# Early-fusion block on one core: the first two norms of a step made two steps ahead, in units 8 to 11 of the last stage

## The chip, the cores and the metric

The kernel runs on one core of a Trainium2 chip. The metric is the time of one execution on the device in microseconds, as the median of the runs. The engines are TensorE (PE: matmuls and transposes; PEld is its weight loading), VectorE (DVE), ScalarE (ACT), GpSimd (POOL) and SyncE (SP, which here issues DMAs). Each engine works through its own queue in order; they wait for each other by semaphores.

## The reference

16 images, each of 36 patch tokens and 77 text tokens (113 rows of 192 features), go through a patch embedding, an attention with memory, a mixture of experts, a grouped attention, and last a block that this case is about. Cut to its core (`h` is the sum so far, `x` its layernorm, which the caller makes):

```python
h = h + _L1_ffn_ref(_layernorm(h, axis=-1), ...)

def _forward(x, ...):
    e = _gelu(_ln(x, r_ln_g, r_ln_b) @ r_in_w.T + r_in_b)      # router features
    ...                                                        # logits -> two hard bits a token
    xa = _ln(x, ln1_g, ln1_b)
    q, k, v = ...                                              # 12 heads of 16
    s = softmax(einsum('bhqd,bhkd->bhqk', q, k) / sqrt(16))
    h = x + bits[:, :, 0:1] * (einsum(s, v) @ wo.T + bo)
    xf = _ln(h, ln2_g, ln2_b)
    ff = _gelu(xf @ fc1_w.T + fc1_b) @ fc2_w.T + fc2_b
    out = h + bits[:, :, 1:2] * ff
    ...                                                        # + low-rank term chosen by the bits
```

Two norms stand at the start of each image's work, one behind the other: the caller's layernorm of `h` (its result is `x`), and the plain part of the block's own norm of `x` (its result is `z`, which both the router's and the attention's scale and shift start from).

## The kernel before

The last stage (`ffn1_phase`) treats the 16 images in four steps of G = 4 images. All rows lie in SBUF in `H` (113 partitions, 16 images of 192). A step's body has 12 units, one for each attention head. Every engine's program is written by hand as `lead`, `body(0)`, a hardware loop over `body(1)` and `body(2)`, `body(3)` and `tail` (function `steps`). The order of each engine's queue is the order of the calls in its `body`.

In body `it`, three steps' work is woven together. The attention of step `it` runs over the units: PE makes the scores of two heads at every even unit, two units ahead (`AHEAD` = 2; in unit 10 these are the first two heads of the next step); DVE takes maximum and difference (`softmax_in`, two instructions, L2553 and L2557, written at unit n for head n + 2, which in units 10 and 11 is head 0 and 1 of the next step); ACT makes the exp; PE turns the result (`turn`) and multiplies by the values (`values`, L2220), and `back` (L2230) turns the outputs. PE can issue the scores of a pair of heads only when DVE has read the two score banks before (`units.free`).

The late part of step `it - 1` (`late_...`: output projection, second residual, MLP, low-rank term) is hung on the units: `late_hh` in unit 1, the statistics of `f_hh` in unit 2, `late_mlp` in units 7 and 8, `late_u` in 9, `late_down` in 10, `late_d` in 11, and `late_up` behind the last unit. PE's `late_up` (L1363 on `work`) needs the copies that DVE's `late_d` makes (L2640, L2641) and the one that ACT makes.

The early part of step `it + 1` (`pre_...`) starts with the two norms. On DVE, `stat` (L2513, L2517: four bn_stats and four bn_aggr) makes mean and variance; POOL's `power` (L2455, L2457) adds epsilon and raises to -1/2; DVE's `norm` (L2523, four tensor_scalar) subtracts and scales. The first norm is `stat(it + 1, 0, rows)` in unit 0 and `pre_x` in unit 2, from `H` to `xnext` (the tile `e_x`); the second is `pre_stat` in unit 3 and `pre_z` in unit 4, from `e_x` to `e_z`. PE turns `e_z` in unit 5 (`pre_z`), and the router and the next step's q, k and v follow. POOL copies `e_x` on to `xmid` and from there to `x` (`keep_mid`, `keep_last`), and adds `f_hh` to `H` (`out`, L2477), which waits for `late_mlp` of unit 8. Body 3 has no next step, and so none of the two norms. Step 0's two norms are made in the stage before.

Of the kernel before, what the change touches and what calls it, by code (L numbers as in the profile page):

```python
# [27 lines left out]
STEPS = B // G  # L28
# [108 lines left out]
class X:  # L137

    rows = 128
# [9 lines left out]
    last = halves * half - rows  # L149
# [1926 lines left out]
def ffn1_phase(nc, dram, S):  # L2076
# [8 lines left out]
    with ExitStack() as ctx:  # L2085
# [361 lines left out]
        @block.gpsimd  # L2447
        def _(pool):
            credit(pool, *rstd_ok, xmid_ok, xlast_ok, hx_ok)

            def power(it, i):

                pool.wait_ge(*done(mean_ok[i], it, 2 * G - 1))
                settle(pool, S)
                nc.gpsimd.tensor_scalar(veps[:, i, :], mv[:, i, :, 1], 1.0, EPS, ALU.mult, ALU.add).then_inc(rstd_ok[i].sem, 1)  # L2455
                pool.wait_ge(*done(rstd_ok[i], it, 0))
                nc.gpsimd.tensor_tensor(rstd[:, i, :], veps[:, i, :], S.mhalf[0:N, 0:G], ALU.pow).then_inc(rstd_ok[i].sem, 1)  # L2457

            def keep_mid(it):

                pool.wait_ge(*done(xlast_ok, it, -1))
                pool.wait_ge(*done(x_ok, it, G - 1))
                settle(pool, S)
                nc.gpsimd.tensor_copy(xmid[:], xnext[:]).then_inc(xmid_ok.sem, 1)

            def keep_last(it):

                pool.wait_ge(*done(hh_ok, it, -1))
                pool.wait_ge(*done(xmid_ok, it, 0))
                settle(pool, S)  # L2470
                nc.gpsimd.tensor_copy(x[:], xmid[:]).then_inc(xlast_ok.sem, 1)

            def out(it):

                pool.wait_ge(*done(out_ok, it, G - 1))
                hg = rows(it)
                nc.gpsimd.tensor_tensor(hg, hg, hh[:], ALU.add).then_inc(hx_ok.sem, 1)  # L2477

            def lead():

                credit(pool, rstd_ok[0], rstd_ok[1])
                keep_mid(0)

            def body(it, first, last):
                if not last:
                    power(it + 1, 0)
                if not first:
                    power(it - 1, 2)
                if not last:
                    power(it + 1, 1)  # L2490
                keep_last(it)
                if not last:
                    keep_mid(it + 1)
                if not first:
                    out(it - 1)

            def tail(it):
                power(it, 2)
                out(it)

            steps(pool, lead, body, tail)

        @block.vector
        def _(dve):
# [26 lines left out]
                return tiles.bank(n)[0:N, 0:2 * D].rearrange("p (g n) -> p g n", g=2)  # L2531


            def pre_x(it):

                dve.wait_ge(*done(xmid_ok, it, -1))
                norm(it, 0, rows(it), xnext, x_ok)

            def pre_stat(it):
                dve.wait_ge(*done(x_ok, it, G - 1))  # L2540
# [114 lines left out]
                    softmax_in(0, n)  # L2655

            def body(it, first, last):
                for n in range(NU):
                    if n + AHEAD < NU or not last:
                        softmax_in(*unit(it, n + AHEAD))  # L2660
                    if n in (5, 9):
                        divide(it, n // 4 - 1)
                    if n == 0 and not first:
                        late_o(it - 1)
                    if n == 0 and not last:
                        stat(it + 1, 0, rows(it + 1))
                    if n == 1 and not first:
                        late_hh(it - 1)
                    if n == 2 and not first:
                        stat(it - 1, 2, hh)  # L2670
                    if n == 2 and not last:
                        pre_x(it + 1)
                    if n == 3 and not last:
                        pre_stat(it + 1)
                    if n == 3 and not first:
                        late_y(it - 1)
                    if n == 4 and not first:
                        late_y_copy(it - 1)
                    if n == 4 and not last:
                        pre_z(it + 1)  # L2680
                    if n == 5 and not last:
                        pre_z_copy(it + 1)
                    if n == 6 and not last:
                        pre_mean(it + 1)
                    if n == 7 and not last:
                        pre_k(it + 1, 0)
                    if n == 7 and not first:
                        late_mlp(it - 1, 0)
                    if n == 8 and not last:
                        pre_k(it + 1, 1)  # L2690
                    if n == 8 and not first:
                        late_mlp(it - 1, 1)
                    if n == 9 and not first:
                        late_u(it - 1)
                    if n == 10 and not last:
                        pre_k(it + 1, 2)
                    if n == 10 and not first:
                        late_down(it - 1)
                    if n == 11 and not first:
                        late_d(it - 1)  # L2700

# [195 lines left out]
```

## Time and profile before

| | us |
|---|---|
| runs shown, median (lowest to highest) | 981.94 (981.36 to 992.75) |
| profiled execution | 989.29 |
| its span, first to last instruction | 987.6 |
| PE busy in the span | 809.7 (82%) |
| DVE busy | 495.7 (50%) |
| POOL busy | 365.1 (37%) |
| ACT busy | 306.8 (31%) |

A group of rows below is one view. In a timeline a row is one instruction, or several like ones in a row, of one engine: its start in us from the span's start, its length in us, the engine and the line of the program, what it writes and from what, the shapes, and their number; in brackets stands how long the engine was idle before it and which instruction ended that. Longer than one instruction's time is a group's time from the first start to the last end. In the view by windows each row is a stretch from one time to another, with each engine's busy time (and number of instructions), and PEclk, the TensorE clock that was granted, as a share of full speed (1.00 is 2.4 GHz, 0.50 is 1.2 GHz).

### The profile page before, as it was taken

To read this page: it belongs to the slowest core of one execution; us is meant where nothing else is said; L and a number is where in the kernel's file an instruction comes from. 1 tells how busy PE (TensorE), PEld (TensorE's weight loads), DVE (VectorE), ACT (ScalarE), POOL (GpSimd) and SP (SyncE) were. 2 spreads that over 40 slices of the span, in tenths; PEclk is the share of its full clock that TensorE was granted. 3 is DMA by queue.
4 is the path that set the end of the run, shared out by engine and by line. 5 is a ranking of instruction groups with operands and counts; after the bars stand their busy time and mean duration, and the time that the engine had idled before them with its cause. 6 is when DMAs were issued, how large, how long until landed. Compare 5 with 4: busy or idle time off the path is not lost.

```text
span 987.6 us, 14813 instructions
## 1 busy us (share of the span) xinstructions
PE 809.7 (82%) x4860; PEld 580.6 (59%) x4860; DVE 495.7 (50%) x1223; ACT 306.8 (31%) x571; POOL 365.1 (37%) x233
## 2 busy tenths in 40 slices
PE   7988872189899999988979788779799899878572
PEld 4665662056667777756767574554646656656351
DVE  4355654524634445748675864363724643533210
ACT  1121421023333333323423337244342253342200
POOL 3015888786810387668786100010200010000000
PEclk9687765579999999987969898959689689989795
DMA  8821113334542344452111000000000000000000
GB/s 234 261 79 47 35 29 72 74 75 117 121 122 82 89 116 111 107 154 62 32 31 27 1 1 1 1 1 1 2 0 2 14 0 0 12 3 1 14 0 15
DMA packets 81395, 52.96 MB, mean 54 GB/s; under 512 B 42942, under 2 KB 76719, under 8 KB 80305
## 3 DMA queue, kind: packets, MB, share of 16 engines
q1 hardware_dynamic: 25026, 28.25, 9.9%
q0 software_dynamic: 40960, 11.98, 6.7%
q10 hardware_dynamic: 15344, 11.87, 4.2%
q8 instruction: 39, 0.64, 0.3%
q14 instruction: 26, 0.21, 0.1%
HBM read 29.53 MB, written 21.69 MB: 52 GB/s over the span
## 4 chain that ended last, share of the span: by engine, by line
PE 64%; DVE 12%; POOL 11%; issue 6%; ACT 3%; DMA 1%; SPq 0%; DVEq 0%; ACTq 0%; POOLq 0%
PE ex_up L1138 6%; PE ex_up L1139 6%; POOL xs_scratch L209 5%; POOL work L220 4%; PE ps L2267 3%; PE ps L2198 3%; PE ex_yp L1161 3%; PE ex_yp L1162 3%; PE ps L1347 2%; PE ps L1354 2%; PE ps L1352 2%; PE ps L1628 2%; PE ps L2207 2%; PE ps L1353 2%; PE a_ps L389 1%
## 5 line engine op out<-in xcount | busy, mean ns | idle before, releaser
L220 POOL DMA_INDIRECT work<-ys_scratch,place x64 | 153.2, 2393 | 88.9 <-DMA ys_scratch<-ex_yb 58.3
L209 POOL DMA_INDIRECT xs_scratch<-e_t,e_routed x64 | 153.1, 2392 | 43.8 <-issue 30.2
L1239 DVE TENSOR_SCALAR ex_bb<-ex_up 128x384 f32<-128x384 f32 x44 | 24.6, 558 | 119.9 <-PE ex_up L1139 88.5
L1138 PE MATMUL ex_up<-e_wa,ex_x 128*128 x176 | 76.7, 518 | 8.1 <-issue 5.3
L1139 PE MATMUL ex_up<-e_wb,e_ex_x 65*128 x176 | 74.7, 506 | 0.0
L2477 POOL TENSOR_TENSOR H<-H,f_hh 113x768 f32 (+1 forms) x4 | 7.2, 1807 | 144.7 <-DVE f_hh L2620 144.7
L2455 POOL TENSOR_SCALAR f_veps<-f_mv 113x4 f32<-113x4 f32 x10 | 1.9, 195 | 147.8 <-DVE f_mv L2517 147.8
L2403 ACT ACTIVATE f_pT<-ps 113x452 f32<-113x452 f32 x48 | 26.2, 547 | 82.0 <-PE ps L2207 81.8
L1139 PEld LDWEIGHTS ex_up<-e_wb,e_ex_x 65*128 65x128 f32 x176 | 35.1, 200 | 25.4 <-issue 3.4
L1196 ACT ACTIVATE ex_sg<-ex_up 128x384 f32<-128x384 f32 x44 | 21.6, 492 | 86.4 <-PE ex_up L1139 79.4
L1138 PEld LDWEIGHTS ex_up<-e_wa,ex_x 128*128 128x128 f32 x176 | 31.2, 196 | 26.3 <-issue 13.7
L2198 PE MATMUL ps<-f_k,f_q 16*113 16x113 f32 x384 | 32.2, 318 | 14.8 <-DVE f_p L2557 13.8
L1161 PE MATMUL ex_yp<-e_wa,ex_a 128*128 x176 | 43.2, 326 | 0.8 <-ACT ex_yb L1203 0.8
L1162 PE MATMUL ex_yp<-e_wb,e_ex_a 65*128 x176 | 43.0, 325 | 0.0
L2207 PE MATMUL ps<-ident,f_p 113*113 113x113 f32 x192 | 38.3, 334 | 3.6 <-ACT f_pT L2403 3.6
L2198 PEld LDWEIGHTS ps<-f_k,f_q 16*113 16x113 f32 x384 | 27.2, 218 | 20.3 <-DVE f_p L2557 13.5
L1121 PE MATMUL ex_xt<-ident,ex_xb 128*128 128x128 f32 x88 | 22.6, 282 | 18.4 <-DMA ex_xb<-xs_scratch 18.4
L2378 ACT ACTIVATE f_p<-f_p 113x452 f32<-113x452 f32 x48 | 27.7, 577 | 31.4 <-DVE f_p L2557 31.0
L2620 DVE SCALAR_TENSOR_TENSOR f_hh<-ps,f_bits,f_hh 113x192 f32<-113x192 f32 x16 | 5.9, 413 | 62.6 <-PE ps L2267 62.6
L2207 PEld LDWEIGHTS ps<-ident,f_p 113*113 113x113 f32 x192 | 29.7, 226 | 12.5 <-issue 10.9
L1203 ACT ACTIVATE ex_yb<-ex_yp 128x384 f32<-128x384 f32 x44 | 21.6, 491 | 47.7 <-issue 29.1
L2553 DVE TENSOR_REDUCE f_mx<-ps 113x4 f32<-113x452 f32 x48 | 29.9, 623 | 12.4 <-PE ps L2198 11.4
(372 smaller groups left out, 1954.4 us busy)
## 6 DMA issues: line engine op xcount, KB each, us to landing
ex_xb<-xs_scratch SPq DMA_DIRECT2D x88, 96.0 KB
ys_scratch<-ex_yb ACTq DMA_DIRECT2D x44, 192.0 KB
e_wa<-in_wa SPq DMA_DIRECT2D x4, 1152.0 KB
xs_scratch<-e_zeros SPq DMA_DIRECT2D x46, 96.0 KB
e_wb<-in_wb SPq DMA_DIRECT2D x4, 576.0 KB
e_wa<-in_patches SPq DMA_DIRECT2D x4, 432.0 KB, 9.3
xs_scratch<-e_zeros ACTq DMA_DIRECT2D x16, 96.0 KB
out<-H SPq DMA_DIRECT2D x4, 339.0 KB
```

Of the source, the lines that this page charges most:

```text
L209: nc.gpsimd.indirect_dma_start(out=dram.xs, out_offset=bass.IndirectOffsetOnAxis(ap=S.pos[:, j, k:k + 1], axis=0), in_=S.t[:, j, :], in_of ...
L220: nc.gpsimd.indirect_dma_start(out=S.yk[:, it % 2, j, k, :], out_offset=None, in_=dram.ys[it // X.steps], in_offset=bass.IndirectOffsetOnA ...
L1138: mm(o, x1[:, p % 3, t], S.wa[:, bass.ds(w, 2 * I)], start=True, stop=False)
L1139: m = mm(o, x2[:, p % 3, t], S.wb[:, bass.ds(w, 2 * I)], start=False, stop=True)
L1161: mm(o, a1[:, p % 2, t], S.wa[:, bass.ds(w, D)], start=True, stop=False)
L1162: m = mm(o, a2[:, p % 2, t], S.wb[:, bass.ds(w, D)], start=False, stop=True)
L2198: m = mm(units.bank(h)[0:N, s], q[r:r + HD, h // HQ, s], k[r:r + HD, h // HQ, s], start=True, stop=True, tile_position=(r, 0))
L2207: m = nc.tensor.transpose(PT[0:N, j * N:(j + 1) * N], p[:, n % (AHEAD + 1), j, :], S.ident[0:N, 0:N])
L2267: m = mm(o, ff[:, f, j * N:(j + 1) * N], S.fc2[:, f, :], start=False, stop=(f == KF - 1))
L2378: cp(pp, pp, ACT.Exp, scale=float(HD) ** -0.5).then_inc(exp_ok.sem, 1)
L2403: cp(pT[:, n % 5, :, :], PT[0:N, 0:GN], ACT.Copy).then_inc(pt_out.sem, 1)
L2553: nv.tensor_reduce(mx[:, n % 2, :], sc, AX.X, ALU.max).then_inc(mx_ok.sem, 1)
```

## The change

The two norms of a step are made one body earlier, and later in it. In `body(it)`, DVE's `stat(it + 2, 0)` now stands at the end of unit 8, `pre_x(it + 2)` at the end of unit 9, `pre_stat(it + 2)` at the end of unit 10, and `pre_z(it + 2)` in unit 11 ahead of `late_d`. Body 0 makes step 1's norms at the old places and step 2's at the new ones. Bodies 1 and 2 have nothing left at the old places; at the new ones body 1 makes step 3's norms, and body 2, which shares the loop's code with it, makes norms of step 0's rows once more (`ahead` is `rows(0)` there), whose results nothing reads. POOL's `power` for them moves behind `out`, and its copies come ahead of them.

```diff
@@ POOL
             def body(it, first, last):
-                if not last:
+                if first:
                     power(it + 1, 0)
-                if not first:
+                    power(it + 1, 1)
+                else:
                     power(it - 1, 2)
-                if not last:
-                    power(it + 1, 1)
                 keep_last(it)
                 if not last:
                     keep_mid(it + 1)
                 if not first:
                     out(it - 1)
+                if not last:
+                    power(it + 2, 0)
+                    power(it + 2, 1)
@@ DVE
             def body(it, first, last):
+                if not last:
+                    ahead = rows(2 if first else (STEPS - 1) * (2 - it))
                 for n in range(NU):
...
-                    if n == 0 and not last:
+                    if n == 0 and first:
                         stat(it + 1, 0, rows(it + 1))
...
-                    if n == 2 and not last:
-                        pre_x(it + 1)
-                    if n == 3 and not last:
+                    if n == 2 and first:
+                        pre_x(it + 1, rows(it + 1))
+                    if n == 3 and first:
                         pre_stat(it + 1)
...
-                    if n == 4 and not last:
+                    if n == 4 and first:
                         pre_z(it + 1)
...
+                    if n == 8 and not last:
+                        stat(it + 2, 0, ahead)
+                    if n == 9 and not last:
+                        pre_x(it + 2, ahead)
+                    if n == 10 and not last:
+                        pre_stat(it + 2)
+                    if n == 11 and not last:
+                        pre_z(it + 2)
                     if n == 11 and not first:
                         late_d(it - 1)
```

What this does to DVE's queue is seen at three places. In the rows, ISA and REGISTER_ALU are waits and address arithmetic; line numbers of the changed kernel are two higher from the POOL program on. First, in the loop (bodies 1 and 2), units 2 and 3, before, from the end of the softmax of unit 4 to the softmax of unit 5:

```order
L2557 TENSOR_TENSOR f_p<-ps,f_mx 113x452
L2513 BN_STATS f_stats<-f_hh 113x6 x4
L2514 ISA
L2517 BN_AGGR f_mv<-f_stats 113x2 x4
L2520 REGISTER_ALU
L2521 ISA
L2523 TENSOR_SCALAR e_x<-H,f_mv,f_rstd 113x192 x4
L2552 REGISTER_ALU
L2553 TENSOR_REDUCE f_mx<-ps 113x4
L2557 TENSOR_TENSOR f_p<-ps,f_mx 113x452
```

The same place in the changed kernel:

```order
L2559 TENSOR_TENSOR f_p<-ps,f_mx 113x452
L2515 BN_STATS f_stats<-f_hh 113x6 x4
L2516 ISA
L2519 BN_AGGR f_mv<-f_stats 113x2 x4
L2554 REGISTER_ALU
L2555 TENSOR_REDUCE f_mx<-ps 113x4
L2559 TENSOR_TENSOR f_p<-ps,f_mx 113x452
```

The norm to `e_x` has gone from between the statistics and the softmax of unit 5. Second, in the loop, units 10 and 11, before, from `late_down` (which writes `work` from `f_sel`) to `late_d` (the two copies to `work`):

```order
L2635 TENSOR_TENSOR work<-ps,f_sel 113x384
L2552 REGISTER_ALU
L2553 TENSOR_REDUCE f_mx<-ps 113x4
L2556 REGISTER_ALU
L2557 TENSOR_TENSOR f_p<-ps,f_mx 113x452
L2639 REGISTER_ALU
L2640 COPY work<-ps 64x452
L2641 COPY work<-ps 64x452
```

The same place in the changed kernel:

```order
L2637 TENSOR_TENSOR work<-ps,f_sel 113x384
L2542 ISA
L2515 BN_STATS f_stats<-e_x 113x6 x4
L2519 BN_AGGR f_mv<-f_stats 113x2 x4
L2554 REGISTER_ALU
L2555 TENSOR_REDUCE f_mx<-ps 113x4
L2558 REGISTER_ALU
L2559 TENSOR_TENSOR f_p<-ps,f_mx 113x452
L2547 ISA
L2525 TENSOR_SCALAR e_z<-e_x,f_mv,f_rstd 113x192 x4
L2641 REGISTER_ALU
L2642 COPY work<-ps 64x452
```

The second `stat` and the norm to `e_z` now stand between `late_down` and the copies of `late_d`. Third, in body 0, units 8 to 10, before, from `pre_k` of unit 8 (L1496) on; the first two rows behind it are the softmax of unit 11, the reciprocal and the product after it the `divide` of unit 9:

```order
L1496 TENSOR_SCALAR f_k<-ps,c4a 128x452
L2553 TENSOR_REDUCE f_mx<-ps 113x4
L2557 TENSOR_TENSOR f_p<-ps,f_mx 113x452
L2577 RECIPROCAL f_den<-ps 113x16
L2582 TENSOR_TENSOR f_o<-ps,f_den 113x4x64
L2553 TENSOR_REDUCE f_mx<-ps 113x4
```

The same place in the changed kernel:

```order
L1496 TENSOR_SCALAR f_k<-ps,c4a 128x452
L2515 BN_STATS f_stats<-H 113x6 x4
L2519 BN_AGGR f_mv<-f_stats 113x2 x4
L2555 TENSOR_REDUCE f_mx<-ps 113x4
L2559 TENSOR_TENSOR f_p<-ps,f_mx 113x452
L2579 RECIPROCAL f_den<-ps 113x16
L2584 TENSOR_TENSOR f_o<-ps,f_den 113x4x64
L2525 TENSOR_SCALAR e_x<-H,f_mv,f_rstd 113x192 x4
L2555 TENSOR_REDUCE f_mx<-ps 113x4
```

The first `stat` stands ahead of the softmax of unit 11, and the norm to `e_x` ahead of the next one. In the loop the same two pieces stand at the same units, behind `late_mlp` and behind `late_u`.

## Rows read from the trace of the kernel before

**Rows 1.** The page's first part: busy us, share of the span, instructions.
```profile
PE 809.7 (82%) x4860; PEld 580.6 (59%) x4860; DVE 495.7 (50%) x1223; ACT 306.8 (31%) x571; POOL 365.1 (37%) x233
```

**Rows 2.** The view by windows: units 0 to 4 of three bodies, three stretches of clock.
```profile
core 0: us, PE busy (x) PEld busy (x) DVE busy (x) ACT busy (x) POOL busy (x), PEclk, DMA share, GB/s
...
691.80:712.70 20.90, 15.48 (x134) 13.39 (x134) 17.26 (x54) 7.22 (x13) 5.22 (x8) 0.70 0.00 1
772.70:795.50 22.80, 18.68 (x133) 15.95 (x132) 17.32 (x54) 7.12 (x13) 5.23 (x8) 0.55 0.04 14
852.60:871.90 19.30, 15.23 (x133) 13.34 (x132) 13.64 (x31) 7.21 (x13) 2.00 (x3) 0.73 0.05 18
...
864.00:870.80 6.80, 5.48 (x56) 4.94 (x60) 5.00 (x10) 2.21 (x4) 2.00 (x3) 0.50 0.03 11
870.80:913.00 42.20, 35.24 (x278) 24.31 (x268) 13.88 (x32) 14.98 (x25) 1.82 (x1) 1.00 0.01 1
...
702.00:722.00 20.00, 15.41 (x103) 11.71 (x102) 15.18 (x43) 8.38 (x14) 4.02 (x6) 0.54 0.00 1
```

**Rows 3.** Timeline of PE: the scores of units 6 and 7 in bodies 1, 2, 3.
```profile
705.78 1.86 PE L2198 MATMUL ps<-f_k,f_q 16*113 16x113 f32 x16 [3.76 <-DVE f_p L2557]
...
788.62 1.86 PE L2198 MATMUL ps<-f_k,f_q 16*113 16x113 f32 x16 [2.57 <-DVE f_p L2557]
...
865.32 1.86 PE L2198 MATMUL ps<-f_k,f_q 16*113 16x113 f32 x16 [2.58 <-DVE f_p L2557]
```

**Rows 4.** Timeline of DVE: body 1, units 0 to 3.
```profile
695.65 1.12 DVE L2513 BATCH_NORM_STATS2 f_stats<-H 113x6 f32 x4
...
701.71 1.13 DVE L2513 BATCH_NORM_STATS2 f_stats<-f_hh 113x6 f32<-113x192 f32 x4
...
703.28 1.25 DVE L2523 TENSOR_SCALAR e_x<-H,f_mv,f_rstd 113x192 f32 x4
704.45 0.62 DVE L2553 TENSOR_REDUCE f_mx<-ps 113x4 f32<-113x452 f32 x1
```

**Rows 5.** Timeline of DVE: body 1, units 9 to 11.
```profile
752.83 0.63 DVE L2553 TENSOR_REDUCE f_mx<-ps 113x4 f32<-113x452 f32 x1 [0.23 <-DVE f_hh L2620]
...
759.54 0.69 DVE L1496 TENSOR_SCALAR f_k<-ps,c4a 128x452 f32<-128x452 f32 x1 [1.42 <-PE ps L1355]
762.19 1.02 DVE L2635 TENSOR_TENSOR work<-ps,f_sel 113x384 f32<-113x384 f32 x2 [1.97 <-PE ps L1366]
763.13 0.62 DVE L2553 TENSOR_REDUCE f_mx<-ps 113x4 f32<-113x452 f32 x1
...
764.48 0.62 DVE L2640 COPY work<-ps 64x452 f32<-64x452 f32 x1
765.11 0.62 DVE L2641 COPY work<-ps 64x452 f32<-64x452 f32 x1
```

**Rows 6.** Timeline of PE: body 1, next scores, `values`, first matmul of `late_up`.
```profile
755.35 1.05 PE L2198 MATMUL ps<-f_k,f_q 16*113 16x113 f32 x16
...
764.37 0.99 PE L2220 MATMUL ps<-f_pT,f_v 113*32 113x113 f32 x32
765.79 0.58 PE L1363 MATMUL ps<-w4a,work 128*113 128x192 f32 x2 [0.43 <-DVE work L2641]
```

**Rows 7.** Timelines of DVE and PE: body 0, softmax of unit 11 and next scores.
```profile
679.29 0.62 DVE L2553 TENSOR_REDUCE f_mx<-ps 113x4 f32<-113x452 f32 x1
...
681.29 1.05 PE L2198 MATMUL ps<-f_k,f_q 16*113 16x113 f32 x16
```

**Rows 8.** Timeline of POOL: one `power`, and `out` in body 1.
```profile
642.65 0.19 POOL L2455 TENSOR_SCALAR f_veps<-f_mv 113x4 f32<-113x4 f32 x1 [6.49 <-DVE f_mv L2517]
642.93 1.01 POOL L2457 TENSOR_TENSOR f_rstd<-f_veps,mhalf 113x4 f32<-113x4 f32 x1
...
752.81 1.80 POOL L2477 TENSOR_TENSOR H<-H,f_hh 113x768 f32 x1 [42.16 <-DVE f_hh L2620]
```

**Rows 9.** Timeline of DVE: the `f_y` norm of body 3, beside a POOL copy.
```profile
865.60 1.65 DVE L2523 TENSOR_SCALAR f_y<-f_hh,f_mv,f_rstd 113x192 f32<-113x192 f32 x4 [0.43 <-POOL f_rstd L2457]
```

More of the change, by code:

```diff
@@ L2531, in pair, with pre_x @@
                 return tiles.bank(n)[0:N, 0:2 * D].rearrange("p (g n) -> p g n", g=2)
-            def pre_x(it):
+            def pre_x(it, src):
                 dve.wait_ge(*done(xmid_ok, it, -1))
-                norm(it, 0, rows(it), xnext, x_ok)
+                norm(it, 0, src, xnext, x_ok)
             def pre_stat(it):
```

## The prediction

> **What bounds the kernel now.** I read the page's busy shares first, then the windows of the last stage, then the timelines of DVE, PE and POOL around the places that the diff touches. PE is busy for 82% of the span and DVE for 50% [rows 1], but a share says nothing of a place: what decides is where PE stands still for DVE. The last stage runs a body of 12 units for each of its four steps, then a tail. I number the bodies 0 to 3; the change edits 0, 1 and 2, and body 3 is the control: it already has no early norms in units 0 to 4.
>
> From a body's first scores to its first `back` (units 0 to 4) body 1 takes 20.9 us, body 2 22.8 and body 3 19.3, with PE's granted clock at 0.70, 0.55 and 0.73 of full (1.00 is 2.4 GHz, 0.50 is 1.2) [rows 2]. Inside that stretch PE waits once for DVE's softmax of unit 5, before the scores of units 6 and 7: 3.76 us in body 1, 2.57 in body 2, 2.58 in body 3 [rows 3]. DVE's queue ahead of that wait holds the statistics of `f_hh`, then `e_x` (the first norm), then the softmax [rows 4]. In units 8 to 11 it is the other way round: PE is nearly gapless at full clock, DVE waits for it (1.42, 1.97 us), and PE waits only 0.43 us for DVE, at `late_up` for the copies of `late_d` [rows 5, 6].
>
> **The change, part by part.** What moves in a body is two `stat` and two `norm`, on DVE, and two `power` on POOL; no DMA, no matmul and no ScalarE instruction moves. A `stat` holds DVE for 701.71 to 703.28 = 1.57 us, a `norm` for 703.28 to 704.45 = 1.17 us [rows 4]; 5.5 us a body in all. Body 0 makes both the old and the new set, and body 2 makes one for a step that does not exist, so the whole program has one set more.
>
> *Gain, units 0 to 4 of bodies 1 and 2.* Ahead of softmax 5 the `e_x` norm goes: 1.17 us of DVE time that PE waits for, in each body: 1.2 us each, 2.4 in sum. The `stat` of H in unit 0 (1.57 us, row at 695.65 [rows 4]) is worth at most that much more, but I take nothing for it: behind it PE's own late matmuls hold the next softmax, and body 3, without it, still waits 2.58 us at this place. The two later pieces (`pre_stat`, `pre_z`) stand before work at which PE does not wait; the wait that is left there is for ScalarE.
>
> *Cost, body 0.* The scores of the next step's units 0 and 1 need softmax 11, and that now stands behind the first `stat`. It began at 679.29; it begins 1.57 later, at 680.86, and its two instructions of 0.63 end at 682.15. PE, which issued those scores at 681.29 without waiting [rows 7], goes on at 682.3: +1.0 us. The three other pieces lie in DVE's waits: body 0 has no late work behind them.
>
> *Cost, bodies 1 and 2.* First the same wait: softmax 11 began at 752.83; behind the `stat` it ends at 755.7, and the scores of 755.35 go at 755.85: +0.5 [rows 5, 6]. The `e_x` norm of unit 9 disappears in DVE's waits of 1.42 and 1.97 us. Then, in unit 10, `late_down` (762.19 to 763.13, set by PE, so 762.7 to 763.6 now) is followed by the second `stat`, to 765.2. Softmax 1 of the next step takes 1.35, to 766.55. The second `norm` comes next and must have POOL's answer first: POOL needs 1.29 us for its pair (642.65 to 643.94 [rows 8]), with the two hand-overs about 1.6 us (an estimate from the 0.2 to 0.3 us that separate an end and a start on two engines in these rows), so 766.8. It ends at 768.0, and only then come the two `late_d` copies, 764.48 to 765.73 = 1.25 us before, 768.0 to 769.2 now [rows 5]. PE's `late_up` started at 765.79; it starts at 769.3: +3.5 us in all, 3.0 of them new idle time between the `values` matmuls (764.37 plus 0.99 [rows 6]) and `late_up`. Queued behind it are `late_up`, `pre_v`, `back` and the next body's scores, so nothing takes it back. ScalarE's copy for `late_d` also stands behind the softmax (its exp comes first), but ends before DVE's copies. Two bodies: 7.0 us.
>
> *Beside POOL.* The first `stat` will begin at 752.83, just as POOL starts H += f_hh (752.81, 1.80 us [rows 8]). No row shows BN_STATS beside a POOL instruction that reads SBUF. The bounds are 0 and 1.8 us. The nearest row is DVE's `f_y` norm beside POOL's copy in body 3, 1.65 us for the group against 1.25 for `e_x` without one [rows 4, 9]. I take that 0.4 on the path in each of the two bodies: 0.8. The Trainium skill's page "SBUF — State Buffer", section "Who interferes with whom", says that only DVE instructions with two SBUF inputs or in a two-port mode share a port with GpSimd, and names copies, casts and tensor_scalar for the latter. By that page the price here would be 0 and the whole sum 0.8 lower; the 1.65 us of `f_y`, a tensor_scalar, agrees with it.
>
> *Clock.* The new idle time (about 765.9 to 769.3) falls in a stretch at full clock. Body 3's wait of 2.58 us is the nearest row: 864.0 to 870.8 ran at 0.50, 5.5 us of it after the wait had ended at 865.32, and from 870.8 on the clock was 1.00 [rows 2, 3]. Half of 5.5 is lost: 2.7 us. The bounds for each body are 0 (the clock holds) and 6.9 us (all PE work from 765.8 to 772.7 takes twice as long). I take 2.7 twice: 5.4.
>
> *Sum.* -2.4 + 1.0 + 7.0 + 0.8 + 5.4 = +11.8 us. The profiled execution took 989.29 us for a span of 987.6 and would take 1001.1. It lies 0.75% above the median of the runs shown, 981.94 (981.36 to 992.75), which gives 981.94 + 11.8 = **993.7 us**.
>
> **The rivals.**
> *Hidden (faster side).* The moved work fits into DVE's waits, as the 50% suggests, and the change costs nothing in units 8 to 11: only the 2.4 us remain, 979.5 us. For it: DVE waits 1.42 and 1.97 us for PE there [rows 5]. Against it: the last two pieces stand between `late_down` and `late_d`, where PE waits for DVE already (0.43 us). It decides if `late_up` still starts within about 0.5 us of the `values` matmuls. Chance 0.12.
> *The clock stays up early (faster side).* With shorter waits, units 0 to 4 of bodies 1 and 2 become body 3's 19.3 us (-1.6, -3.5), and the clock is back at 1.00 after `back`, as in body 3; body 1 ran at 0.54 from 702 to 722, so 712.7 to 722 at half speed gives another -4.6 [rows 2]. Against this stand 1.0 + 7.0 and no clock loss: net -1.7, 980.2 us. Against it: a mean of 0.55 leaves full clock for a tenth of body 2's stretch, about 2.3 us, while its wait for DVE ends only at 788.62 [rows 2, 3]; its clock fell without that wait, so a shorter one need not mend it. It decides if PE's wait before the scores of units 6 and 7 no longer takes the clock to 0.50. Chance 0.13.
> *The clock stays down.* Each new idle time costs the full 6.9 us, and body 3 begins slow, like body 2 (22.8 for 19.3, +3.5): 993.7 + 2 x 4.2 + 3.5 = 1005.6 us. For it: body 2's 22.8 us at 0.55. Chance 0.15.
>
> **How the numbers follow.** My forecast has 0.60, with its own range of 987 to 1000 us (the clock term from 0 to 5 a body, the POOL term from 0 to 0.8). For 8 in 10 the range must take in both faster cases, at 979.5 and 980.2, with some us of spread, and the near part of the last one: 978 to 1002 us. A change of 2%, about what a measurement of this kernel can tell from no change, is 19.6 us. Slower by more than that (over 1001.6) needs most of the last case: 0.12. Faster by more (under 962.3) is in none of the cases: 0.02. Within 2%: 0.86.
>
> **What would show it.** In the changed kernel's trace: (1) in bodies 1 and 2 PE's `late_up` (L1363 behind `values`) should wait 3 to 4 us for the `late_d` copies, against 0.43; (2) the second norm (`e_z`) should itself wait some 0.2 us for POOL's `f_rstd`; (3) the scores at the end of body 0 should wait about 1 us for softmax 11; (4) PE's wait before the scores of units 6 and 7 should shrink by about 1.2 us in bodies 1 and 2; (5) the clock should read 0.50 in a part of `late_up` and `pre_v`; (6) BN_STATS beside POOL should show whether it grows beyond 0.34 us. If (1) is missing, the first rival holds; if (5) is, the sum is 5.4 lower; if the early clock of bodies 1 and 2 is that of body 3 or better, the second rival holds.

## The result, and the profile after

The changed kernel takes **991.43 us** (median of 20 runs, 983.48 to 1010.40) and the kernel before 986.28 us (median of 20 runs beside them). The ratio of the runs is **1.0092, 95% interval 1.0065 to 1.0119**: 6.4 to 11.7 us slower, nearest 9.1. (A ratio leaves disturbed runs out, so it is not the quotient of the two medians, which lie 5.2 us apart.) That is no difference by the 2% line, but a loss by the interval. The prediction was 993.7 us, +11.8.

The profiled execution took 996.72 us for a span of 995.0. The page's busy shares, to be read beside [rows 1]:

```profile
PE 808.3 (81%) x4860; PEld 577.8 (58%) x4860; DVE 503.1 (51%) x1247; ACT 306.2 (31%) x571; POOL 368.3 (37%) x237
```

They say as little as before. The places say more. PE's timeline at the scores that end body 0, the scores of units 6 and 7, the scores that end body 1, and `late_up` in bodies 1 and 2:

```profile
682.42 1.16 PE L2198 MATMUL ps<-f_k,f_q 16*113 16x113 f32 x16 [0.91 <-DVE f_p L2559]
...
705.90 1.86 PE L2198 MATMUL ps<-f_k,f_q 16*113 16x113 f32 x16 [2.29 <-DVE f_p L2559]
...
754.62 1.05 PE L2198 MATMUL ps<-f_k,f_q 16*113 16x113 f32 x16 [0.65 <-DVE f_p L2559]
...
768.15 0.63 PE L1363 MATMUL ps<-w4a,work 128*113 128x192 f32 x2 [3.52 <-DVE work L2643]
...
787.91 1.86 PE L2198 MATMUL ps<-f_k,f_q 16*113 16x113 f32 x16 [2.28 <-DVE f_p L2559]
...
851.70 0.98 PE L1363 MATMUL ps<-w4a,work 128*113 128x192 f32 x2 [3.52 <-DVE work L2643]
```

`late_up` waits 3.52 us where it waited 0.43 [rows 6]; the scores of units 6 and 7 wait 2.29 and 2.28 where they waited 3.76 and 2.57 [rows 3]; the scores at the ends of bodies 0 and 1 now wait 0.91 and 0.65. DVE's timeline of body 1 shows who holds `late_up` up; it answers to [rows 5]:

```profile
751.63 1.14 DVE L2515 BATCH_NORM_STATS2 f_stats<-H 113x6 f32 x4 [0.48 <-DVE f_hh L2622]
...
761.46 1.02 DVE L2637 TENSOR_TENSOR work<-ps,f_sel 113x384 f32<-113x384 f32 x2 [1.96 <-PE ps L1366]
762.40 1.13 DVE L2515 BATCH_NORM_STATS2 f_stats<-e_x 113x6 f32<-113x192 f32 x4
763.68 0.38 DVE L2519 BATCH_NORM_AGGREGATE f_mv<-f_stats 113x2 f32<-113x6 f32 x4
763.97 0.60 DVE L2555 TENSOR_REDUCE f_mx<-ps 113x4 f32<-113x452 f32 x1
764.69 0.63 DVE L2559 TENSOR_TENSOR f_p<-ps,f_mx 113x452 f32<-113x452 f32 x1
765.68 1.25 DVE L2525 TENSOR_SCALAR e_z<-e_x,f_mv,f_rstd 113x192 f32<-113x192 f32 x4 [0.36 <-POOL f_rstd L2457]
766.85 0.61 DVE L2642 COPY work<-ps 64x452 f32<-64x452 f32 x1
767.47 0.62 DVE L2643 COPY work<-ps 64x452 f32<-64x452 f32 x1
```

Between `late_down` (761.46) and the two `late_d` copies (766.85, 767.47) stand the second `stat`, the softmax, a wait of 0.36 us for POOL and the second norm. PE has finished `values` at 764.63 and starts `late_up` at 768.15, 0.06 us after the second copy has ended (768.09).

Last the view by windows of the same profile: units 0 to 4 of bodies 1, 2 and 3 (the first, fourth and last row), and for bodies 1 and 2 also the stretch from `back` to `late_up` and the one from `late_up` to the next body's first scores. The columns are those of [rows 2]; PEclk is the third number from the end.

```profile
694.59:712.80 18.21, 14.09 (x133) 11.99 (x133) 14.85 (x34) 7.05 (x13) 2.82 (x4) 0.75 0.01 1
712.80:768.15 55.35, 49.37 (x303) 31.06 (x303) 24.03 (x60) 20.41 (x34) 4.23 (x5) 0.93 0.00 1
768.15:776.61 8.46, 8.46 (x45) 5.70 (x45) 2.96 (x11) 0.49 (x1) 0.00 (x0) 0.80 0.01 3
776.61:794.81 18.20, 14.08 (x134) 11.99 (x133) 14.36 (x32) 7.05 (x13) 2.82 (x4) 0.75 0.05 18
794.81:851.70 56.89, 50.92 (x303) 31.36 (x303) 24.03 (x60) 20.42 (x34) 4.22 (x5) 0.89 0.00 0
851.70:861.17 9.47, 9.47 (x44) 6.47 (x44) 2.95 (x11) 0.49 (x1) 0.00 (x0) 0.70 0.01 3
861.17:878.96 17.79, 13.82 (x134) 11.91 (x133) 13.50 (x31) 7.00 (x13) 1.98 (x3) 0.81 0.06 19
```

Units 0 to 4 won more than forecast (20.9 and 22.8 before [rows 2]), and `late_up` and what follows, 6.92 us before, take 8.46 and 9.47 at a clock of 0.80 and 0.70.

### The profile page after: what moved, and what is told of

Same layout as the page of the kernel before. It is cut to its first block, busy times and chain, and to the rows that moved or that the text cites. A ratio compares the mean times of both kernels' runs of the same rounds, so it can differ in the third digit from the quotient of the medians.

```text
span 995.0 us, 14853 instructions
## 1 busy us (share of the span) xinstructions
PE 808.3 (81%) x4860; PEld 577.8 (58%) x4860; DVE 503.1 (51%) x1247; ACT 306.2 (31%) x571; POOL 368.3 (37%) x237
## 4 chain that ended last, share of the span: by engine, by line
PE 61%; POOL 14%; DVE 10%; issue 7%; ACT 3%; DMA 2%; ACTq 0%; SPq 0%; DVEq 0%; POOLq 0%
POOL xs_scratch L209 6%; PE ex_up L1138 6%; POOL work L220 6%; PE ex_up L1139 6%; PE ps L2267 3%; PE ps L2198 3%; PE ex_yp L1161 3%; PE ex_yp L1162 3%; PE ps L1352 2%; PE ps L1354 2%; PE ps L1353 2%; PE ps L1347 2%; PE ps L2207 2%; PE ps L1363 2%; PE ps L1365 1%
## 5 line engine op out<-in xcount | busy, mean ns | idle before, releaser
L1138 PE MATMUL ex_up<-e_wa,ex_x 128*128 x176 | 75.8, 513 | 10.2 <-issue 6.8
L1836 ACT ACTIVATE a_p<-a_p 113x452 f32<-113x452 f32 x40 | 23.1, 578 | 39.6 <-DVE a_p L1954 39.6
```

The source lines that it names most:

```text
L1138: mm(o, x1[:, p % 3, t], S.wa[:, bass.ds(w, 2 * I)], start=True, stop=False)
```

## The experiments

Everything ahead of the last stage is the same code in all kernels. In the profiles its length is 620.1 to 643.3 us, so a part of every difference of single spans is not the change's. I therefore read each profile from the last stage's first scores on, cut at the first scores of each body. In the table, late_up is its wait in bodies 1 and 2, and d is the ratio less 1, in us of the median of the kernel before, timed beside it.

| kernel | body 0 | body 1 | body 2 | body 3 and tail | stage | late_up | d, us | ratio (95%) |
|---|---|---|---|---|---|---|---|---|
| before | 57.3 | 80.9 | 79.9 | 135.0 | 353.1 | 0.43 | | |
| e11, before again | 57.3 | 80.9 | 79.9 | 134.9 | 353.0 | 0.43 | | |
| after | 59.9 | 82.0 | 84.6 | 133.8 | 360.3 | 3.52 | +9.1 | 1.0092 (1.0065 to 1.0119) |
| e6, after again | 60.0 | 84.5 | 78.7 | 133.7 | 356.9 | 3.52 | +11.6 | 1.0118 (1.0071 to 1.0166) |
| e1, gain only | 57.4 | 74.8 | 74.8 | 139.1 | 346.2 | 0.43 | -11.0 | 0.9888 (0.9836 to 0.9939) |
| e2, cost only | 63.3 | 82.3 | 82.0 | 133.5 | 361.2 | 3.08 | +11.8 | 1.0120 (1.0071 to 1.0169) |
| e3, norm after late_d | 61.6 | 75.9 | 75.6 | 133.6 | 346.7 | 1.91 | +4.3 | 1.0044 (0.9991 to 1.0096) |
| e10, stat and norm after late_d | 61.6 | 74.8 | 75.8 | 134.3 | 346.5 | 0.43 | +0.9 | 1.0009 (0.9960 to 1.0059) |
| e5, first norm only | 63.3 | 74.5 | 78.2 | 139.8 | 355.8 | 0.43 | +2.7 | 1.0027 (0.9991 to 1.0063) |
| e4, in the waits | 59.0 | 74.7 | 74.8 | 135.6 | 344.1 | 0.43 | -8.7 | 0.9912 (0.9859 to 0.9964) |
| e9, the same | 57.4 | 74.8 | 74.9 | 141.1 | 348.2 | 0.43 | -2.8 | 0.9972 (0.9926 to 1.0017) |
| e12, the same | 57.3 | 74.8 | 79.5 | 138.6 | 350.2 | 0.43 | -3.8 | 0.9961 (0.9928 to 0.9994) |

**The two halves apart.** My theory was that the time goes to PE's waits at the place where the pieces were put. e1 takes the four pieces out of units 8 to 11 and leaves their signals:

```diff
-stat(it + 2, 0, ahead)              # unit 8
+dve.sem_inc(mean_ok[0].sem, 2 * G)
-pre_x(it + 2, ahead)                # unit 9
+dve.sem_inc(x_ok.sem, G)
 ...                                 # units 10 and 11 in the same way
```

> The changed kernel without its four pieces in units 8 to 11: the first two norms of steps 2 and 3 are left out (their readers use old contents), so units 0 to 4 of bodies 1 and 2 are relieved and nothing is paid for it. Theory (the cost sits where the pieces were put): body 0's scores wait, and the 3.5 us before late_up in bodies 1 and 2, go back to 0 and 0.4; the time is 2.4 us under the kernel before if only DVE's norm counts, some 6 under it if units 0 to 4 again take about 18.3 us as in the changed kernel. Rival A (the longer time of the changed kernel comes from POOL's and the queue's new order, not from the DVE pieces): no faster than the kernel before. Rival B (the short units 0 to 4 of the changed kernel are only a clock that had rested in the new idle time): units 0 to 4 are back at 20.9 and 22.8 us, and the gain is 0 to 2.4 us.

Windows of e1, units 0 to 4 of body 1 and the rest of that body (body 2 is the same to 0.01 us):

```profile
689.31:708.69 19.38, 15.44 (x133) 13.36 (x133) 14.36 (x32) 7.26 (x13) 2.82 (x4) 0.74 0.00 1
708.69:764.15 55.46, 52.52 (x346) 32.88 (x346) 22.04 (x46) 20.89 (x35) 4.22 (x5) 1.00 0.01 2
```

By its ratio e1 is 11.0 us under the kernel before (6.0 to 16.2), and its profiled stage is 6.9 us shorter. POOL has the changed order here, so rival A falls. Rival B is half true: the 18.2 us of the changed kernel are not reached, but 19.4 are, and from `back` on the clock stays at 1.00 where the kernel before had 0.89 and 0.96 (e11 below). e2 does the opposite, the kernel before with the same four pieces added:

```diff
+if n == 8 and not last:
+    stat(it, 3, rows(it))
+if n == 9 and not last:
+    more(it, 3, rows(it), dx, dx_ok)      # the norm's four tensor_scalar, to a spare tile
+if n == 10 and not last:
+    dve.wait_ge(*done(dx_ok, it, G - 1))
+    stat(it, 4, dx)
+if n == 11 and not last:
+    more(it, 4, dx, dz, dz_ok)
 if n == 11 and not first:
     late_d(it - 1)
```

> The kernel before with the four pieces added in units 8 to 11 of bodies 0 to 2, writing to buffers that nobody reads; units 0 to 4 stay as they were, and POOL gets nothing new, so the added second norm waits for no POOL result. Theory: late_up in bodies 1 and 2 waits 2 to 3 us (3.5 less what POOL's answer holds), body 0's scores about 1 us, and each of the three gaps brings 1 to 3 us of half clock: 6 to 12 us over the kernel before. Rival A (it is POOL's answer, that stands between the second stat and the second norm, that delays late_up, not DVE's own work): late_up's wait stays under 1.5 us and the time within 4 us of the kernel before. Rival B (the whole difference is clock): the waits are there but no PE work runs slower behind them, and the time is 4 to 6 us over the kernel before.

PE's timeline of e2 at the scores of units 6 and 7 and at `late_up`, and windows of units 0 to 4 of body 1 and of `late_up` to the next scores:

```profile
704.90 1.87 PE L2199 MATMUL ps<-f_k,f_q 16*113 16x113 f32 x16 [4.51 <-DVE f_p L2564]
...
765.18 0.58 PE L1363 MATMUL ps<-w4a,work 128*113 128x192 f32 x2 [3.08 <-DVE work L2648]
```

```profile
691.36:711.80 20.44, 14.09 (x134) 11.99 (x133) 17.49 (x55) 7.00 (x13) 5.22 (x8) 0.75 0.00 1
765.18:773.69 8.51, 8.51 (x45) 5.96 (x45) 2.95 (x11) 0.49 (x1) 0.00 (x0) 0.80 0.02 3
```

`late_up` waits 3.08 us without any wait for POOL: of the 3.52, POOL's answer makes 0.44 and DVE's own work the rest. Rivals A and B fall. The two halves have the expected signs, but they do not add up to the whole: -11.0 + 11.8 = +0.8 us by the ratios, each to within some 5 us, for +9.1 and +11.6 of the whole change; -6.9 + 8.1 = +1.2 us by the profiled stages, for +7.3 and +3.9. The waits of these kernels do repeat; which part the clock has in the rest stays open. e2 also prices the old places at an equal clock (0.75): 20.44 us with the pieces in units 0 to 4, 18.21 without them in the changed kernel, 20.18 and 18.20 in body 2: 2.2 and 2.0 us a body.

**Which piece delays late_up.** e3 moves the second norm behind `late_d`, e10 the second `stat` as well:

```diff
-if n == 11 and not last:
-    pre_z(it + 2)
 if n == 11 and not first:
     late_d(it - 1)
+if n == 11 and not last:
+    pre_z(it + 2)              # e10: pre_stat(it + 2) ahead of it, and none in unit 10
```

> The changed kernel with one edit: the second norm (pre_z) of unit 11 stands behind late_d, not ahead of it. Theory: late_up's wait in bodies 1 and 2 falls from 3.5 us by what the norm and its wait for POOL took (1.25 us of e_z and 0.36 of wait, and more if softmax 1 is not in between) to about 1.9 us, and the time by 3 to 4 us against the changed kernel, so some 5 us over the kernel before. If also the half clock behind late_up goes, 3 us less again. Rival (late_d is late for another reason: its down-projection or ScalarE's copy): the wait stays at 3 us or more and the time stays that of the changed kernel.

> The changed kernel with both pieces of the second norm (its stat from unit 10, the norm from unit 11) behind late_d. Theory (late_up's 3.52 us are 0.43 of before, 1.5 of the stat and 1.6 of the norm with its wait for POOL): late_up is back at 0.43 us; the scores' 0.65 stays, since the first stat is still in unit 8; bodies 1 and 2 near 74 to 76 us, time 6 us or more under the changed kernel. Rival (the first stat, in unit 8, also delays late_down and so late_up): the wait stays above 1 us. A third way: the router's and late_up's own DVE work now stands behind the pieces and PE waits 1 to 4 us at pre_logits or at the next scores instead.

PE's `late_up` of body 1, first in e3, then in e10, and e3's window from there to the next scores:

```profile
750.70 0.58 PE L1363 MATMUL ps<-w4a,work 128*113 128x192 f32 x2 [1.91 <-DVE work L2643]
```

```profile
760.71 0.58 PE L1363 MATMUL ps<-w4a,work 128*113 128x192 f32 x2 [0.43 <-DVE work L2643]
```

```profile
750.70:757.62 6.92, 6.92 (x44) 4.85 (x44) 4.11 (x15) 0.76 (x2) 0.00 (x0) 1.00 0.02 5
```

3.52, 1.91, 0.43: the norm with its wait for POOL is 1.61 us, the `stat` 1.48, and the first `stat` in unit 8 adds nothing here. e3's profile also keeps the clock at 1.00 behind the shorter wait (6.92 us), in both bodies. Against the changed kernel I expected 3 to 4 us, or some 7 with the clock; the ratios (1.0044 for 1.0092 and 1.0118) put it at 5 to 7 us, but their intervals overlap, so that the times alone don't show a gain; the profiled stage is 10 to 14 us shorter than in the two profiles of the changed kernel. e10 is back at the kernel before (1.0009), 8 us or more under the changed kernel as expected. From `late_up` to the next scores it takes 6.92 and 6.93 us as before, so no new wait stands there and the third way falls. It doesn't beat the kernel before, though its bodies 1 and 2 are 10 us shorter in its profile. 4.3 of that is lost in body 0, whose last scores wait 0.91 us as in the changed kernel, since the first `stat` still stands in unit 8; that the other 6 us don't show in its ratio (-3.9 to +5.8 us) stays open. The window from these scores to body 1, in e10:

```profile
679.05:692.82 13.77, 13.09 (x93) 7.96 (x93) 7.37 (x25) 4.18 (x8) 1.36 (x3) 0.75 0.00 1
```

The same stretch of e9 (further below), where these scores do not wait:

```profile
672.81:683.35 10.54, 9.86 (x94) 6.57 (x93) 9.00 (x35) 4.78 (x9) 1.91 (x4) 1.00 0.01 2
```

It is 10.54 us in the kernel before, e1, e4 and e9, and 12.2 to 13.8 in the six profiles in which the scores waited 0.91 us (12.17 in after and e6, 13.77 to 13.80 in e2, e3, e5 and e10). PE is idle for 0.68 us in either of these two windows, so the rest is the clock (1.00 and 0.75): where these scores wait, it costs the 0.9 us and 1.6 to 3.3 us of clock behind it.

**The first norm alone.** e5 makes only the first norm early and leaves the second in units 3 and 4:

```diff
-if n == 3 and first:
+if n == 3 and not last:
     pre_stat(it + 1)
 ...                            # pre_z in unit 4 the same; units 10 and 11 have none,
                                # and POOL's power for it is back at its old place
```

> Only the first norm of a step is made early (its stat in unit 8, the norm in unit 9); the second norm stays in units 3 and 4 of bodies 1 and 2 as before the change. Theory (late_up waits for late_d because the second stat and the second norm stand ahead of it): late_up waits 0.4 us again, so nothing is lost there and no half clock follows; the scores at the ends of bodies 0 to 2 still wait 0.6 to 0.9 us behind the first stat; units 0 to 4 take 18 to 19.5 us, since the e_x norm and the first stat are gone from them. Time 4 to 7 us under the changed kernel, and 0 to 6 under the kernel before. Rival (the early stretch is eased only if both norms leave it): units 0 to 4 stay at 20 us or more and the time is that of the kernel before or over it.

```profile
697.08:715.28 18.20, 14.06 (x133) 11.99 (x132) 14.72 (x42) 7.05 (x13) 4.01 (x6) 0.81 0.01 1
```

This is the window of units 0 to 4 of body 1: 18.20 us, as in the changed kernel, with the second norm still there. The second norm was covered in units 3 and 4; its move brought nothing there and cost 3.1 us a body in `late_up`'s wait. So of the rival the part on units 0 to 4 falls. The time was expected 0 to 6 us under the kernel before and 4 to 7 under the changed kernel; it is 2.7 us over the former by its ratio (-0.9 to +6.2, across no change), as the rival had it, and some 6 to 9 under the latter. In its profile bodies 1 and 2 gain 8.0 us, body 0 loses 6.0 (the scores' wait and the clock) and body 3 with the tail 4.8, where the code and the waits are the same and the granted clock is not.

**What the old places were worth.** Two kernels give e1 one piece back in bodies 1 and 2: e7 a `stat` of H in unit 0, e8 a norm of H in unit 2, both to buffers that nobody reads:

```diff
+if n == 0 and not (first or last):      # e7
+    stat(it - 1, 3, rows(it + 1))
+if n == 2 and not (first or last):      # e8: four tensor_scalar H -> dx
```

> The kernel of e1 (changed kernel without its four pieces in units 8 to 11, so the norms of steps 2 and 3 are left out) with one piece of DVE work given back to unit 0 of bodies 1 and 2: a stat of H (1.57 us) that nobody reads. Theory, as predicted (the stat lies behind PE's own late matmuls and costs nothing): the waits before the scores of units 6 and 7 stay at 2.29 us and units 0 to 4 near 19.4 us, as in e1. Rival (the stat is the piece whose removal eased units 0 to 4): the wait grows by over 0.5 us, or the clock of these units falls to 0.5 to 0.7 and they take over 20.5 us.

> The kernel of e1 (norms of steps 2 and 3 left out) with a norm of H (1.17 us of DVE) given back to unit 2 of bodies 1 and 2, where e_x stood, writing a buffer that nobody reads. Theory, as predicted (this norm stands ahead of the softmax for which PE waits): the wait before the scores of units 6 and 7 grows from 2.29 to about 3.5 us and units 0 to 4 by 1.2 us or more. Rival (the norm too was covered, and the removed wait was for POOL's answer or the stat): the wait stays under 2.6 us.

PE's scores of units 6 and 7 in body 1, of e7 and of e8:

```profile
710.65 1.87 PE L2198 MATMUL ps<-f_k,f_q 16*113 16x113 f32 x16 [2.38 <-DVE f_p L2559]
```

```profile
700.25 1.86 PE L2199 MATMUL ps<-f_k,f_q 16*113 16x113 f32 x16 [3.44 <-DVE f_p L2560]
```

2.29 in e1, 2.38 with the `stat`, 3.44 with the norm, and 2.29 and 3.44 in body 2. So the norm is worth 1.15 us of wait and the `stat` 0.1 by itself, nearly as the prediction had it, in these profiles; the 3.76 of [rows 3], with both and the same pace of PE in body 1, leaves at most 0.3 for it beside the norm. The lengths follow the clock too: units 0 to 4 of e7 take 19.47 us in body 1 and 21.05 at a clock of 0.62 in body 2, which is what its rival asked for; but e12 (below), without the `stat`, has 21.04 us at 0.62 there, so that it is no sign of the `stat`. In e8 they take 20.53 us, 1.15 more than in e1, and 19.08 at a clock of 0.82 in body 2, with the same wait. e2 has 2.2 and 2.0 us for all pieces. That fits a `stat` that is free only where PE goes through units 0 and 1 slowly: from a body's first scores to its second takes 7.22 us in body 1 of e7, 6.05 in e2 (and in body 2 of e8, where the norm's 3.44 is the same at either pace). This is argued and not shown: for the `stat` alone at the faster pace there is no run.

**The changed kernel and the kernel before once more.**

> The changed kernel once more, unchanged, beside the others, for a second profile and a time on the same chip. Theory: the waits are fixed by the order of the queues and come back to the hundredth (late_up 3.52, the scores 0.65 and 2.29 us), while the clock behind them may fall at other places, so that the last stage's length moves by some us. Rival (the waits themselves vary from one execution to the next): late_up's wait differs by more than 0.3 us. Time 4 to 9 us over the kernel before.

> The kernel before once more, for a second profile of it. Theory: its waits come back (late_up 0.43 us, before the scores of units 6 and 7 2.6 to 3.8 us), and units 0 to 4 of bodies 1 and 2 again run at a mean clock of 0.55 to 0.75, 19 to 23 us each. Rival (the 0.55 of body 2 was an accident of the one profile, and the gain in the changed kernel with it): both at 0.74 and 19.4 us.

e6 repeats the waits to the hundredth (3.52 twice, 0.91, 0.66, 2.29 twice), but bodies 1 and 2 are 84.5 and 78.7 for 82.0 and 84.6. Its ratio gives 11.6 us (7.0 to 16.3) over the kernel before, where 4 to 9 were expected. Windows of e11, cut like those of after: units 0 to 4, to `late_up`, to the next scores, then the first two of body 2:

```profile
698.30:719.17 20.87, 15.44 (x134) 13.37 (x133) 17.24 (x54) 7.22 (x13) 5.20 (x8) 0.70 0.00 1
719.17:772.26 53.09, 50.85 (x302) 31.32 (x302) 20.11 (x39) 20.17 (x34) 1.81 (x1) 0.89 0.00 1
772.26:779.18 6.92, 6.92 (x44) 4.85 (x44) 2.95 (x11) 0.83 (x2) 0.00 (x0) 1.00 0.02 3
779.18:802.00 22.82, 18.68 (x134) 15.93 (x133) 17.34 (x54) 7.11 (x13) 5.22 (x8) 0.55 0.04 14
802.00:852.14 50.14, 47.26 (x302) 29.49 (x303) 20.10 (x39) 20.05 (x34) 1.81 (x1) 0.96 0.00 0
```

The lengths of units 0 to 4 in [rows 2] come back to within 0.03 us, and the 0.55 of body 2 is there again: it was no accident of one profile.

**A place that costs nothing.** e4 puts the pieces where DVE waits for PE anyway; e9 and e12 are the same kernel again:

```diff
-if n == 8 and not last:    stat(it + 2, 0, ahead)
-if n == 9 and not last:    pre_x(it + 2, ahead)
-if n == 10 and not last:   pre_stat(it + 2)
-if n == 11 and not last:   pre_z(it + 2)
 late_u(it - 1)                     # unit 9
+stat(it + 2, 0, ahead)
 pre_k(it + 1, 2)                   # unit 10
+pre_x(it + 2, ahead)
 late_down(it - 1)
 ...
 router(it)                         # behind the units
+pre_stat(it + 2)
 late_up(it - 1)
+pre_z(it + 2)                      # body 0: behind pre_logits
```

> The changed kernel with the four pieces put where DVE waits for PE anyway: the first stat in unit 9 behind late_u, the first norm in unit 10 ahead of late_down, the second stat behind the loop of units (behind the router's work), the second norm behind late_up, in body 0 behind the first pre_logits. Theory: late_up waits 0.4 to 0.6 us again, the scores at the ends of bodies 0 to 2 under 0.3 us, units 0 to 4 keep 18.3 us: 2 to 8 us under the kernel before. Rival A (DVE has no room at all before the next body: what is added anywhere in units 8 to 11 or behind them comes out at PE): a new wait of 1 to 3 us shows up at back or at the next body's scores, and the time is at or over the kernel before. Rival B (what the clock does is independent of these waits): the waits are gone but some stretch of 3 to 6 us is at half clock in each body, and the time is within 2 us of the kernel before.

> The kernel of e4 (the four pieces in DVE's own waits) once more, unchanged, for a second set of times and a second profile. Theory: no PE wait of 1 us or more in bodies 0 to 2 but the 2.29 us before the scores of units 6 and 7, late_up at 0.43, bodies 1 and 2 near 74.8 us each, and a time 4 to 10 us under the kernel before. Rival (e4's gain was the clock's luck): bodies 1 and 2 near 80 us as in the kernel before, time within 3 us of it.

> The kernel of e4 and e9 a third time, to settle whether it is faster than the kernel before: the first set of times gave 0.9912 (0.9859 to 0.9964), the second 0.9972 (0.9926 to 1.0017). Theory: bodies 0, 1 and 2 near 57.4 to 59, 74.8 and 74.8 us again, and a ratio of 0.991 to 0.998. Rival (what bodies 1 and 2 gain is lost again by the clock in body 3 and the tail, 141.1 us in the profile of e9 and 135.6 in that of e4, against 135.0 before): body 3 and the tail at 139 us or more, ratio 0.998 or over.

DVE's timeline of e4, body 1, then PE's `late_up` there:

```profile
761.09 1.14 DVE L2515 BATCH_NORM_STATS2 f_stats<-H 113x6 f32 x4
...
764.54 1.24 DVE L2525 TENSOR_SCALAR e_x<-H,f_mv,f_rstd 113x192 f32 x4
766.54 1.02 DVE L2637 TENSOR_TENSOR work<-ps,f_sel 113x384 f32<-113x384 f32 x2 [0.76 <-PE ps L1366]
...
769.46 0.62 DVE L2643 COPY work<-ps 64x452 f32<-64x452 f32 x1
...
770.87 1.14 DVE L2515 BATCH_NORM_STATS2 f_stats<-e_x 113x6 f32<-113x192 f32 x4
...
773.07 1.02 DVE L2651 TENSOR_TENSOR H<-ps,H 113x384 f32 x2 [0.54 <-PE ps L1366]
774.15 1.25 DVE L2525 TENSOR_SCALAR e_z<-e_x,f_mv,f_rstd 113x192 f32<-113x192 f32 x4
```

```profile
770.13 0.58 PE L1363 MATMUL ps<-w4a,work 128*113 128x192 f32 x2 [0.43 <-DVE work L2643]
```

POOL's answer for the second norm:

```profile
773.00 1.01 POOL L2457 TENSOR_TENSOR f_rstd<-f_veps,mhalf 113x4 f32<-113x4 f32 x1
```

DVE still waits 0.76 us ahead of `late_down` and 0.54 ahead of the sums into H, so the pieces behind and ahead of these came out of its waits; POOL's answer for the second norm is out at 774.01, 0.14 us before it begins. `late_up` is at 0.43, and bodies 1 and 2 take 74.7 to 74.9 us in five of six cases (79.5 in e12's body 2, at a lower clock). e1, which leaves the pieces out, has 74.8: here they cost nothing. Rival A falls. Rival B is right on the clock and not on the time: units 0 to 4 did not keep 18.3 us but take 19.2 and 19.4 at 0.73 and 0.74, as in e1. The three ratios, weighted by the inverse squares of their half-widths, give 0.995 (0.993 to 0.998): 2 to 7 us under the kernel before, the best of the versions that do all the work. e9 alone is 2.8 us under it (-7.3 to +1.7), less than the 4 to 10 expected; its bodies of 74.8 and 74.9 us speak against its rival, its time does not. The gain is less than the 11 us that bodies 1 and 2 win in most of the profiles. There body 3 and the tail, whose code is the same, give part of it back: 138.6 us in e12 and 141.1 in e9, at a granted clock of 0.80 and 0.77, for 135.0 at 0.82 (e4 135.6 at 0.82). In that part e12's rival all but holds (138.6 us, 139 expected by it); its ratio of 0.998 lies in the interval too, above the 0.9961 measured.

## Why the prediction was right, and where it was off

Cut at the prediction's places, the profiled stage grew by 7.3 us (353.06 to 360.34; the parts are rounded): body 0 +2.6; units 0 to 4 of bodies 1 and 2 -2.6 and -4.6; from there to `late_up` +2.2 and +6.8; `late_up` to the next scores +1.5 and +2.5; body 3 and the tail -1.2.

- *The mechanism and the waits: right.* `late_up`'s wait was predicted at 3.44 us and is 3.52, for the reasons given; e3 and e10 show both. The scores' wait was predicted at 1.0 us in body 0 and 0.5 in bodies 1 and 2, and is 0.91 and 0.65. New waits come to 0.9 + 2 x (0.65 + 3.09) = 8.4 us, for 8.0 predicted.
- *`e_z`'s own wait for POOL:* 0.36 us, predicted some 0.2.
- *The gain in units 0 to 4: the right piece, too small a size.* PE's wait shrank by 1.5 and 0.3 us where 1.2 each was predicted. The rows that I read spoke against 1.2 in body 2: it waited 2.57 us with both pieces ahead, body 3 waited 2.58 without them [rows 3]. e8 shows the 1.15 of the norm, e2 2.0 to 2.2 for all pieces at equal clock: the nothing that I took for the `stat` would then hold only at a low clock (argued, see e7). The stretches shrank by 7.25 us in sum, of which 1.8 are waits; the rest, 5.5, is the clock. In body 2 the clock fell to 0.50 at 2.5 us after the body's first scores in the kernel before, and at 8.9 us after them in the changed one. The two stretches, before and then after:

```profile
775.20:799.20 24.00, 19.87 (x124) 17.05 (x126) 18.11 (x56) 7.98 (x16) 5.23 (x8) 0.50 0.03 11
```

```profile
785.50:806.50 21.00, 17.89 (x108) 12.55 (x106) 12.39 (x26) 8.78 (x15) 2.82 (x4) 0.51 0.02 6
```

  My second rival named this (it put units 0 to 4 at 19.3 us); I gave it 0.13 and treated it as a case apart, where its gain belonged into the sum.
- *The clock: the wrong step.* I priced what the new gap takes (2.7 us a body) and not what it gives back. It takes 1.5 and 2.5 (8.46 and 9.47 us for 6.92), and 1.6 to 3.3 in body 0, for which I had nothing. But bodies 1 and 2 together are 5.8 us longer, and their waits alone make 7.5 - 1.8 = 5.7: the clock's net share there is about 0, where I had +5.4. It gave 5.5 us in units 0 to 4 and took 1.5 between `back` and `late_up`, where the slow stretch of body 2 now lies in part, and 4.1 behind `late_up`. In e6 the net share is -3.2 (2.5 - 5.7).
- *BN_STATS beside POOL: 0, not 0.8.* The group at 751.63 takes 1.14 us while POOL's H += f_hh runs (the row below), and the group at 762.40, without POOL, 1.13. The Trainium skill's page "SBUF — State Buffer", section "Who interferes with whom", lists for DVE only two-input and two-port forms as sharing a port with GpSimd; by that the price was 0, and the trace agrees.

```profile
751.36 1.81 POOL L2477 TENSOR_TENSOR H<-H,f_hh 113x768 f32 x1 [43.34 <-DVE f_hh L2622]
```

- *The rivals.* "Hidden" falls with the 3.52 us. "The clock stays up early" was right on its place and wrong on its sum: e1 and e4 show its 74.8 us bodies, but the changed kernel pays for the gap in `late_up`. "The clock stays down" falls: behind `late_up` 1.5 and 2.5 us were lost, not 6.9, and body 3's first units got shorter (17.8 us for 19.3).

By terms the profile has -1.8 (for -2.4) of waits removed, +8.4 (for +8.0) of new ones, 0 (for +0.8) beside POOL, and +0.6 of clock (body 0 +1.7, bodies 1 and 2 +0.1, body 3 and the tail -1.2) for +5.4: 7.3 for 11.8, rounded. The waits were sized to 0.6 us in sum; the clock term carries the miss. That 993.7 came within 2.3 us of the measured 991.43 is in part luck: the kernel before, timed beside it, was 4.3 us slower (986.28) than the 981.94 that I added to, and of the 11.8 us that I added, 5.4 were a clock term that the two profiles put at +0.6 and -2.8. What stays open is the timed ratio: its +6.4 to +11.7 us take in the 7.3 of the first profile, but e6's +7.0 to +16.3 lie above the 3.9 of its own. The clock differs from execution to execution, and two profiles don't average it.

## What to carry to other kernels

An engine's busy share doesn't say where it has room: work moved to another place of its queue was free here where that engine waits anyway, and it must not stand ahead of the copy that the bound engine waits for. Price a moved piece by the order of its new queue (the new waits of PE came out to 0.15 us), and look for the waits of the moving engine itself: with the same four pieces the kernel was 9 us slower ahead of `late_d` and some 4 us faster with them a few instructions away, in DVE's own waits. Where the granted clock differs between the stretches, take its gain and its loss into one sum, since a stretch can get clock back while another loses it.

## What the runs showed of the hardware

- Behind PE waits of 3.08 to 3.52 us at `late_up` the granted clock fell to 0.50 for part of the next 7 us in all six cases (8.46 to 9.47 us for 6.92), behind waits of 1.91 and 0.43 us there in none. At the end of body 0 it fell behind a wait of 0.91 us in all six (12.2 to 13.8 us for 10.54).
- In the kernel before, the clock was also at 0.50 where PE does not wait at all, in units 0 and 1 of body 2. From the body's first scores to its second PE is busy without a gap, first at 1.00, then at 0.50:

```profile
772.71:775.20 2.49, 2.49 (x30) 2.21 (x30) 1.49 (x4) 0.83 (x2) 0.00 (x0) 1.00 0.06 20
775.20:781.35 6.15, 6.15 (x21) 5.37 (x21) 3.94 (x13) 1.84 (x4) 1.21 (x2) 0.50 0.07 23
```

- Which stretches are slow repeats to some hundredths of a microsecond in one kernel (before and e11) and not in others (after and e6, e9 and e12), with the same waits. I can't say from these runs what decides it.
- A norm on DVE (four tensor_scalar) beside two POOL copies took nearly twice its time, 2.23 us for the 1.25 of the other norms; PE had no idle time behind it:

```profile
706.19 2.23 DVE L2525 TENSOR_SCALAR f_y<-f_hh,f_mv,f_rstd 113x192 f32<-113x192 f32 x4 [0.34 <-POOL f_rstd L2457]
```

```profile
706.11 0.82 POOL L2471 COPY f_x<-f_xmid 113x768 f32<-113x768 f32 x1
707.18 0.84 POOL L2464 COPY f_xmid<-e_x 113x768 f32<-113x768 f32 x1 [0.25 <-POOL f_x L2471]
```
